# Attention: four PSUM banks shared by all products, product pieces between the groups of transposes, and the maximum in two halves

**Profile.** How to read it: one execution, slowest core, us unless ns; L and a number is a source line. 1 busy time by engine, 2 the same in 40 slices (tenths; PEclk the granted TensorE clock), 3 DMA queues, 4 the chain that set the end, 5 groups by cost and what they waited for, 6 DMA issues and landing times. The chain is left out here.

```text
span 4145.4 us, 67773 instructions
## 1 busy us (share of the span) xinstructions
PE 3722.0 (90%) x22120; PEld 2239.3 (54%) x22120; DVE 2976.1 (72%) x3486; ACT 1395.2 (34%) x3618; POOL 1556.8 (38%) x1324
## 2 busy tenths in 40 slices
PE   8999996499999999999997999788888888888887
PEld 4555554333323323333335888666677777666775
DVE  5999999599989989989995555455545455555453
ACT  3666665111111111111112111244444444444443
POOL 2888888255445544445444000012211121122111
PEclk9999997599999999999998999899999999999998
DMA  3444443689988889888876666423222222222221
GB/s 129 148 158 149 159 150 138 146 181 189 186 174 184 181 166 185 187 172 182 172 171 258 253 248 245 123 77 85 84 73 78 76 89 78 76 83 83 73 64 44
DMA packets 296096, 590.64 MB, mean 142 GB/s; under 512 B 62048, under 2 KB 111824, under 8 KB 277968
## 3 DMA queue, kind: packets, MB, share of 16 engines
q1 hardware_dynamic: 243152, 487.29, 45.0%
q10 hardware_dynamic: 47616, 83.91, 7.3%
q0 software_dynamic: 5120, 16.78, 1.0%
HBM read 400.12 MB, written 187.70 MB: 142 GB/s over the span
## 5 line engine op out<-in xcount | busy, mean ns | idle before, releaser
L860 DVE CUSTOM_DVE_ANT_0 sc_state<-sc_state,sc_bx_ps,sc_kc 128x1024 f32<-128x1024 f32 x1024 | 1297.7, 1337 | 50.7 <-PE sc_bx_ps L786 49.2
L812 PE MATMUL sc_y_ps<-sc_state,sc_c_cols 128*32 128x512 f32 x4088 | 552.6, 613 | 0.0
L786 PEld LDWEIGHTS sc_bx_ps<-sc_x_rows,sc_b_rows 48*128 48x128 bf16 x2048 | 98.5, 93 | 699.9 <-DVE sc_state L860 440.3
L786 PE MATMUL sc_bx_ps<-sc_x_rows,sc_b_rows 48*128 48x512 bf16 x2048 | 405.3, 393 | 75.6 <-DMA sc_x_rows<-xparts 35.8
L258 PE MATMUL fr_xr_ps<-fr_xT,win 128*128 128x512 f32 x1024 | 461.6, 594 | 0.0
L1473 ACT ACTIVATE at_probs<-at_scores,at_less 128x128 f32<-128x128 f32 x1024 | 360.1, 389 | 165.4 <-DVE at_less L1581 165.4
L892 ACT ACTIVATE sc_gate<-sc_gate_ps 128x512 f32<-128x512 f32 x128 | 76.5, 597 | 868.6 <-issue 627.3
L1231 POOL TENSOR_TENSOR scales<-scales,at_x 128x512 f32<-128x512 f32 x64 | 94.6, 1478 | 728.3 <-DVE scales L1601 728.3
L297 DVE SCALAR_TENSOR_TENSOR fr_conv<-fr_xr_ps,conv_w,fr_conv 128x508 f32<-128x508 f32 (+2 forms) x384 | 284.4, 741 | 74.6 <-ACT fr_conv L354 65.6
L258 PEld LDWEIGHTS fr_xr_ps<-fr_xT,win 128*128 128x128 f32 x1024 | 195.3, 191 | 210.2 <-issue 206.8
L749 POOL TENSOR_TENSOR sc_b_rows<-sc_b_rows,sc_mask 112x1024 bf16<-112x1024 bf16 x128 | 270.8, 2138 | 14.6 <-DMA sc_b_rows<-bparts 14.4
(11 more groups left out here) (204 smaller groups left out, 7269.8 us busy)
## 6 DMA issues: line engine op xcount, KB each, us to landing
sc_x_rows<-xparts SPq DMA_DIRECT2D x384, 256.0 KB, 8.9
xparts<-fr_parts SPq DMA_DIRECT2D x384, 128.0 KB, 1.7
dx<-fr_dx SPq DMA_DIRECT2D x64, 512.0 KB, 2.6
sc_dx<-dx SPq DMA_DIRECT2D x256, 128.0 KB, 11.3
gate<-sc_gate ACTq DMA_DIRECT2D x128, 256.0 KB, 9.5
y<-sc_y ACTq DMA_DIRECT2D x256, 128.0 KB, 6.2
me_y<-y SPq DMA_DIRECT2D x32, 1024.0 KB, 9.1
me_gate<-gate SPq DMA_DIRECT2D x64, 512.0 KB, 6.9
```

What stands on the lines that cost most here:

```text
L786: mm = pe.matmul(bx_ps[g][:, dh * 512:(dh + 1) * 512], b_rows[rows, par, g, t], x_rows[rows, par, g, t * 512:(t + 1) * 512], start=True, s ...
L812: mm = pe.matmul(y_ps[t // 4][rows, :], c_cols[:, at_par, g, t], state[:, t % 2, g, dh * 512:(dh + 1) * 512], start=t % 4 == 0, stop=t % 4 ...
L860: op = nc.vector._custom_dve(bass.dve_ops.TENSOR_ADD_SAT, out=state[:, t % 2, g], in0=state[:, 1 - t % 2, g], in1=bx_ps[g][:], s0=kc[:, pa ...
```

**Old kernel.**

- median of three runs: 4150.32 us (4145.65 to 4153.95)
- profiled execution, own time / span: 4147.09 us / 4145.4 us
- mean granted clock of TensorE: 0.953 of full speed
- TensorE (PE) busy: 3722.0 us, 90% of the span
- VectorE (DVE) busy: 2976.1 us, 72%
- ScalarE (ACT) busy: 1395.2 us, 34%
- GpSimd (POOL) busy: 1556.8 us, 38%
- 3400 to 3600 us (attention): PE / DVE / ACT busy: 174.35 / 101.30 / 91.90 us of 200

**Task.**

```python
x = x * s1[:, None, :]
x = (x - mu) * jax.lax.rsqrt(var + EPS_IN)
q = heads(jnp.einsum('bsh,oh->bso', x, q_weight) * q_dc[:, None, :])
k = heads(jnp.einsum('bsh,oh->bso', x, k_weight) * k_dc[:, None, :])
v_flat = jnp.einsum('bsh,oh->bso', x, v_weight) * v_dc[:, None, :] * s2[:, None, :]
attn = jax.nn.softmax(jnp.einsum('bhqd,bhkd->bhqk', q, k) * scale, axis=-1)   # 16 heads of 32
out = jnp.einsum('bhqk,bhkd->bhqd', attn, v).transpose(0, 2, 1, 3).reshape(B, S, H)
out = jnp.einsum('bsh,oh->bso', out, w_weight) * w_dc[:, None, :]
skip = jnp.einsum('bsh,oh->bso', v_flat, u_weight) * u_dc[:, None, :]
return out + skip
```

**Modification.** The two main and two side banks become one set of four (bank_a to bank_d), with a table that says which bank each product, turn and mix uses. The four turns of the probabilities of a sequence have a product cut into three pieces (5, 3 and 4 matmuls) laid between and behind them: a piece of u_product(0), u_product(1), u_product(3), and of the next quad's first k_chunk. The heads are grouped by the bank of PSUM in which their scores lie, so that the maximum is taken in two halves of two banks each, and the exponents of a half wait for that half alone. The first scores of a quad wait for q and k chunk by chunk. The order of work on TensorE, ScalarE and VectorE is changed to go with it; on GpSimd finish comes earlier among the additions. The waits and bank tables of the other functions (turn_norm, q_chunk, k_chunk, v_rows, turn_v and the evictions) change in the same way and are left out below.

```diff
...
-        main = [m.ps(f"main{i}", [P, 512]) for i in range(2)]
-        side = [m.ps(f"side{i}", [P, 4, S]) for i in range(2)]
+        bank_a, bank_b, bank_c, bank_d = (m.ps(n, [P, 4, S]) for n in ("bank_a", "bank_b", "bank_c", "bank_d"))
+        of_q, of_k, of_v = (bank_a, bank_b, bank_a, bank_b), (bank_c, bank_a, bank_c, bank_a), (bank_b, bank_c, bank_a, bank_c)
+        of_vT, of_nT = (bank_d, bank_b, bank_d, bank_b), (bank_b, bank_b, bank_a, bank_b)
+        of_u, of_w = (bank_c, bank_c, bank_d, bank_c), (bank_c, bank_c, bank_c, bank_b)
...
-            def split_products(out, lhs, rhs, sem):
-
+            def split_products(bank, lhs, rhs, sem, first=0, last=3 * KC):
+
+                out = bank[:].rearrange("p a t -> p (a t)")
                 terms = [(lp, rp, i) for lp, rp in ((0, 0), (1, 0), (0, 1)) for i in range(KC)]
-                for at, (lp, rp, i) in enumerate(terms):
+                for at in range(first, last):
+                    lp, rp, i = terms[at]
                     mm = pe.matmul(out, lhs(lp, i), rhs(rp, i), start=at == 0, stop=at == len(terms) - 1)
-                mm.then_inc(s[sem], 1)
+                if last == len(terms):
+                    mm.then_inc(s[sem], 1)
 
...
             def score(q, b):
 
-                if b == 0:
-                    pe.wait_ge(s["q_done"], 4 * q + 4)
-                    pe.wait_ge(s["k_copied"], 4 * q + 4)
                 reached(pe, s["exp_done"], 16 * q + 4 * b)
                 for i in range(4):
+                    if b == 0:
+                        pe.wait_ge(s["q_done"], 4 * q + i + 1)
+                        pe.wait_ge(s["k_copied"], 4 * q + i + 1)
                     for j in range(4):
                         r = slice(32 * j, 32 * j + 32)
                         mm = pe.matmul(scores[:, j, i], qT[r, i, b * S:(b + 1) * S], kT[r, i, b * S:(b + 1) * S], start=True, stop=True)
                 mm.then_inc(s["s_ready"], 1)
 
-            def u_product(q, b):
-                pe.wait_ge(s["vT_low"], 4 * q + b + 1)
-                if b == 0:
+            def u_product(q, b, first=0, last=3 * KC):
+
+                if first == 0:
+                    pe.wait_ge(s["vT_low"], 4 * q + b + 1)
+                    if b == 0:
+                        pe.wait_ge(s["v_done"], 4 * q + 4)
+                    elif b == 2:
+                        pe.wait_ge(s["o_low"], 4 * q + 2)
+                    else:
+                        pe.wait_ge(s["w_done"], 4 * q + (1 if b == 1 else 2))
+                cols = slice(b * S, (b + 1) * S)
+                split_products(of_u[b], lambda part, i: (vT_high, vT_low)[part][:, i, cols], lambda part, i: wu[part][:, i], "u_ready", first, last)
+
+            def w_product(q, b):
+
+                pe.wait_ge(s["o_low"], 4 * q + b + 1)
+                pe.wait_ge(s["u_done"], 4 * q + (b + 1 if b < 2 else 4))
+                split_products(of_w[b], lambda part, i: (o_high, o_low)[part][:, i], lambda part, i: ww[part][:, i], "w_ready")
+
+            def turn_probs(q, b, i, last=False):
+
+                bank = (bank_a, bank_b)[i % 2]
+                pe.wait_ge(s["p_done"], 8 * q + 2 * b + i // 2 + 1)
+                if i >= 2:
+                    pe.wait_ge(s["pT_copied"], 16 * q + 4 * b + i - 1)
+                elif b == 0 and i == 0:
                     pe.wait_ge(s["v_done"], 4 * q + 3)
-                else:
-                    pe.wait_ge(s["pT_copied"], 16 * q + 4 * b)
-                cols = slice(b * S, (b + 1) * S)
-                split_products(main[(0, 1, 1, 1)[b]][:], lambda part, i: (vT_high, vT_low)[part][:, i, cols], lambda part, i: wu[part][:, i], "u_ready")
-
-            def w_product(q, b, last=False):
-
-                pe.wait_ge(s["o_low"], 4 * q + b + 1)
-                if b == 2 and not last:
-                    pe.wait_ge(s["q_done"], 4 * q + 5)
+                elif b == 0:
+                    pe.wait_ge(s["vT_low"], 4 * q + 4)
                 elif b == 3 and not last:
-                    pe.wait_ge(s["k_copied"], 4 * q + 5)
-                else:
-                    pe.wait_ge(s["pT_copied"], 16 * q + 4 * b + 4)
-                split_products(main[(0, 0, 0, 1)[b]][:], lambda part, i: (o_high, o_low)[part][:, i], lambda part, i: ww[part][:, i], "w_ready")
-
-            def turn_probs(q, b, last=False):
-
-                for i in range(4):
-                    pe.wait_ge(s["p_done"], 8 * q + 2 * b + i // 2 + 1)
-                    if i >= 2:
-                        pe.wait_ge(s["pT_copied"], 16 * q + 4 * b + i - 1)
-                    elif b == 3 and not last:
-                        pe.wait_ge(s["q_done"], 4 * q + 7 + i)
-                    elif i == 0:
-                        pe.wait_ge(s["v_done" if b == 0 else "u_done"], 4 * q + (4 if b == 0 else b + 1))
-                    else:
-                        pe.wait_ge(s["u_done" if b == 0 else "w_done"], 4 * q + (1 if b == 0 else b))
-                    for j in range(4):
-                        mm = pe.transpose(main[1 - i % 2][:, j * P:(j + 1) * P], probs[:, b % 2, j, i * S:(i + 1) * S], k["ident"][:])
-                    mm.then_inc(s["pT_ready"], 1)
+                    pe.wait_ge(s["q_done"], 4 * q + 7 + i)
+                elif b < 3 and not last and (b, i) != (1, 0):
+                    pe.wait_ge(s["n_low"], 4 * q + 4 + {(1, 1): 1, (2, 0): 3, (2, 1): 4}[b, i])
+                for j in range(4):
+                    mm = pe.transpose(bank[:, j], probs[:, b % 2, i, j * S:(j + 1) * S], k["ident"][:])
+                mm.then_inc(s["pT_ready"], 1)
 
             def mix(q, b):
 
                 pe.wait_ge(s["pT_copied"], 16 * q + 4 * b + 4)
                 if b == 0:
                     pe.wait_ge(s["vT_low"], 4 * q + 3)
+                elif b == 2:
+                    pe.wait_ge(s["u_done"], 4 * q + 3)
                 else:
                     pe.wait_ge(s["o_low"], 4 * q + b)
                 for i in range(4):
                     for j in range(4):
                         h = 4 * i + j
-                        mm = pe.matmul(side[0][32 * j:32 * j + 32, i], v[:, b, h * HD:(h + 1) * HD],
-                                       probsT[:, i, j * S:(j + 1) * S], start=True, stop=True)
+                        mm = pe.matmul(bank_d[32 * j:32 * j + 32, i], v[:, b, h * HD:(h + 1) * HD],
+                                       probsT[:, j, i * S:(i + 1) * S], start=True, stop=True)
                 mm.then_inc(s["o_ready"], 1)
+
+            def turns_and(q, b, product, last=False):
+
+                turn_probs(q, b, 0, last)
+                product(0, 5)
+                turn_probs(q, b, 1, last)
+                turn_probs(q, b, 2, last)
+                product(5, 8)
+                turn_probs(q, b, 3, last)
+                product(8, 3 * KC)
 
...
@@ -1393,10 +1412,10 @@
             def step(q):
                 before, now, after = holds(q - 1), holds(q), holds(q, ahead=1)
                 if not now:
-                    w_product(q - 1, 2, True)
-                    turn_probs(q - 1, 3, True)
+                    w_product(q - 1, 2)
+                    turns_and(q - 1, 3, lambda first, last: None, True)
                     mix(q - 1, 3)
-                    w_product(q - 1, 3, True)
+                    w_product(q - 1, 3)
                     return
                 q_chunk(q, 0)
                 q_chunk(q, 1)
@@ -1405,9 +1424,10 @@
                 q_chunk(q, 2)
                 q_chunk(q, 3)
                 if before:
-                    turn_probs(q - 1, 3)
+                    turns_and(q - 1, 3, lambda first, last: k_chunk(q, 0, first, last))
                     mix(q - 1, 3)
-                k_chunk(q, 0)
+                else:
+                    k_chunk(q, 0)
                 k_chunk(q, 1)
                 if before:
                     w_product(q - 1, 3)
@@ -1423,28 +1443,25 @@
                 v_rows(q, 3)
                 turn_v(q, 2)
                 turn_v(q, 3)
-                u_product(q, 0)
-                turn_probs(q, 0)
+                turns_and(q, 0, lambda first, last: u_product(q, 0, first, last))
                 mix(q, 0)
-                u_product(q, 1)
-                score(q, 2)
                 if after:
                     turn_norm(q + 1, 0)
                 w_product(q, 0)
-                turn_probs(q, 1)
+                score(q, 2)
+                turns_and(q, 1, lambda first, last: u_product(q, 1, first, last), not after)
                 mix(q, 1)
-                u_product(q, 2)
                 if after:
                     turn_norm(q + 1, 1)
                 w_product(q, 1)
-                score(q, 3)
                 if after:
                     turn_norm(q + 1, 2)
-                turn_probs(q, 2)
-                mix(q, 2)
+                u_product(q, 2)
                 if after:
                     turn_norm(q + 1, 3)
-                u_product(q, 3)
+                score(q, 3)
```

(171 more changed lines are left out.)

14 lines of the change are left out of this document (2 added, 12 removed).

**Forecast.** The prediction took TensorE to bound the attention: 180 us of waits and slow running removed, less 29 and 16 us for new waits, made 135 us faster, 4015 us, 8 times in 10 between 3980 and 4070.

**Outcome.** The edit saved 5.1% of the run time.

The changed kernel takes 3939.98 us (median of four runs, 3934.62 to 3942.76) against 4148.66 us for the kernel before beside it: a ratio of 0.9494, 95% interval 0.9478 to 0.9511, or about 209 us less.

The account below looks back on a forecast made before the run.

Parts of the forecast that it names:

- The main cause: In the attention TensorE bounds the kernel; its idle time, mostly inside the groups of turns, is what can be won.
- the sum of what can be won: Attention: 152 us of TensorE's waits and 27 us of slow running; the change should remove nearly all of these 180 us.
- The waits it named: TensorE's waits: 83.2 us for copies of turned probabilities, 43.9 us ahead of the mix, 25.4 us for the result's bank.
- The waits it left out: TensorE's attention waits outside the 152 us for copies, mix and the result's bank; the forecast's sum had no term for them.
- The slow clock: TensorE runs slow after the 4.30 us wait, in mix and turns ahead of it: 1.7 us per quad, 27 us in all.
- Its picture of the cause: Once per quad, exponents of sequence 3 ahead of copies of sequence 2 make TensorE wait 4.30 us, then run slow.
- The new wait ahead of w_product: Sequences 0 and 1, between mix and w_product: waits for high and low part, 0.9 us twice per quad, 29 us.
- The way it named to a slower kernel: Both new waits ahead of w_product grow to 4.30 us with slow turns and mix, 192 us: about 4178 us; slower 0.05.
- The new wait ahead of the second turn of sequence 0: The first group's second turn waits for the bank of vT_low: an estimated 1 us per quad, 16 us.

**Why the prediction was wrong, and what it had right.**

The main cause is the one it named: TensorE, which bounds the attention, stopped waiting inside and around the groups of turns, and its half clock went with the waits in all but the attention's two ends. The step that failed is the sum of what can be won. It counted 152 us of waits and 27 us of slow clock; the runs show 194 us of waits and 54 us of busy time. It also charged 16 us for a new wait that measured 6.4 us. So the predicted 4015 us (3980 to 4070) was too high by 75 us.

- Main cause. In the attention TensorE's idle time fell from 229.6 to 71.5 us and its busy time from 1285.8 to 1231.5 us, with the same 9472 matmuls: 158.1 and 54.2 us make up the 212 us between the two spans.
- The waits it named (83.2 us for copies between turns, 43.9 us ahead of the mix, 25.4 us for the result's bank, 152 us in all): right. After the change 0.7 us of them is left.
- The waits it left out: wrong by omission. It put all other waits of TensorE in the attention at nothing, without a reason. The waits of the kernel before also have 12.0 us for the bank of u, 24.1 us ahead of the scores (11.3, 10.6 and 2.2) and 5.5 us for the bank of q, 42 us in all; they are gone as well:

```profile
PE at_main L1373 <- DVE scales L1601: 12.0, 16, 0.8
PE at_scores L1337 <- ACT at_kT L1462: 11.3, 13, 0.9
PE at_scores L1337 <- ACT at_probs L1473: 10.6, 15, 0.7
...
PE at_main L1373 <- DVE at_qT L1562: 5.5, 15, 0.4
...
PE at_scores L1337 <- issue: 2.2, 3, 0.7
```

- The slow clock: mis-sized. Once per quad TensorE waited 4.30 us for copies, since ScalarE did exponents of sequence 3 ahead of the copies of sequence 2. The prediction took two turns and the mix behind that wait to be slow, 1.7 us per quad and 27 us in all. The turn and the first product behind the mix were slow too, as the kernel before shows:

```profile
3356.27 1.07 PE L1373 MATMUL at_main<-ident,at_probs 128*128 128x128 f32 x8 [1.53 <-DVE at_result L1606]
...
3359.94 1.20 PE L1274 MATMUL at_main<-Wu_high,at_vT_high 128*128 128x512 f32 x4
...
3367.98 0.66 PE L1287 MATMUL at_side<-ident,at_xs 128*128 128x128 f32 x4
...
3378.33 1.12 PE L1287 MATMUL at_side<-ident,at_xs 128*128 128x128 f32 x4
3379.09 1.59 PE L1274 MATMUL at_main<-Wu_high,at_vT_high 128*128 128x512 f32 x4
```

The two turns took 1.97 us where their likes took 1.07, the mix 1.93 instead of 1.08, the turn behind it 1.12 instead of 0.66, and the product 1.59 instead of 1.20. That is 2.6 us per quad, or 42 us in 16 quads, an estimate from these rows; the mix is as slow in all 16. The other 12 of the 54.2 us of busy time are not traced to a cause; the closer spacing of matmuls and the two ends of the attention are candidates.

Its picture of the cause was too narrow as well: with that wait alone taken out of the kernel before, busy time fell by 14.5 us only, and the clock still went to half in ten of the 16 quads, behind a stretch with no wait over 1.51 us. It came back whole in the middle of the attention when the short waits inside the turns were filled too. The Trainium skill, "TensorE: Matmul & The Clock Gate", section "A second HAM failure mode: psum-queue depth-cycling", says of a bf16 kernel that frequent short idle times between groups of matmuls made the clock swing between its two levels. The traces here agree, in float32: 0.50 at 3238.5 us with that wait taken out, 1.00 throughout from 2800 to 3800 us in the changed kernel.

- The new wait ahead of w_product, for the high and the low part of the mixed rows: right, 29 us forecast, 30.1 us measured, as 0.599 and 0.692 us less a short turn. The way it named to a slower kernel, this wait grown to 4.30 us, did not come: the longest was 1.4 us.
- The new wait ahead of the second turn of sequence 0, for the bank of v's low part: 16 us forecast, 1 us per quad without a row to work it out from; 6.4 us measured, 0.40 us per quad.
- The corrected sum is 152 + 42 + 54 - 30 - 6 = 212 us between the profiled executions; the medians differ by 209 us.

Which part gave it: the banks as one set with their waits, the scores that wait for q and k chunk by chunk, and the new order of work, without the pieces and without the exponents moved, give 115 us (4034.59 against 4149.24 us). In that kernel the waits for the banks of the result, u and q and ahead of the scores (67 us) are gone, those for copies between turns fall from 83.2 to 37.0 us, busy time falls by 28.3 us, and the new wait ahead of w_product costs 28.7 us. The pieces between the turns then give 70 us (3964.95 us), and the exponents of sequence 3 behind the copies 25 us (3939.98 us). In the kernel before that last move alone is worth 80 us (4069.37 us), since there the turns follow the scores of sequence 3 almost at once; with the pieces put back into one product between those scores and the turns it is worth nothing (4036.19 against 4034.59 us). The parts overlap and do not add. The maximum in two halves is worth nothing (3938.06 us with one piece). How the 115 us divide between the banks and the order was not tried.

**What to carry to other kernels.**

Where one engine is the bound, sum all its waits in the stage from the table, the small ones too, and add the busy time that comes back when the clock stays whole. Here 42 us of small waits and 54 us of busy time, most of it clock by the estimate above, were 96 of 212 us. A chain of transpose, copy and transpose can be filled by cutting the nearest independent product into pieces a little longer than the copy, given a free bank to keep it open in. Before crediting a reordering, ask what else covers the same wait: a move that was worth 80 us in one order was worth nothing in another.

**What was not expected of the hardware.**

The clock of TensorE fell to half without a long wait. In the kernel before with the exponents moved, TensorE was busy 9.94 of 12.0 and then 6.58 of 8.5 us, with no wait over 1.51 us, and then ran at 0.50 and 0.53 for 6.5 us. In the changed kernel with the pieces put back, the mix behind waits of 1.23 and 0.69 us took 1.94 us instead of 1.08. With the pieces in place a wait of 1.48 us once per quad left busy time within 6.0 us of the changed kernel's.

What both falls share is that TensorE had done nothing but turns and waits right ahead of them, for 4.87 and 4.51 us; the same order of work passed without a fall in other quads. The pieces fill the waits and also stand between the turns, so no run separates the short waits from the turns as the cause.
